# A two-stage convolution: the stages of neighbouring image pairs take turns on TensorE by halves

## What was changed

TensorE now does, for each q: stage 1 of image 0 of pair q+1; a wait for both halves of `z_lo` of pair q, then column half 0 of stage 2 of pair q (three matmuls); stage 1 of image 1 of pair q+1; column half 1 of stage 2 of pair q (six matmuls). VectorE, which did both z_lo of pair q+1 and then both y of pair q, now does z_lo of image 0, y of half 0, z_lo of image 1, y of half 1. ScalarE's order stays. The branches for kind "D" and the tile `z_raw`, which no instruction used, go. The number of matmuls and their operands stay as they are.

TensorE:

```diff
@@ -263,59 +261,51 @@
                 pe.wait_ge(first_split, 1)
                 pe.matmul(ps, x_hi[:, 0, 0, j], t_lo[:, 0, 0, :], start=False, stop=True)
 
-            def stage1(i, pair, first=False):
+            def stage1_wait(i, pair):
+                q = pair % PAIRS
+                pe.wait_ge(x_split, PAIRS * i + pair + 1)
+                if q % 2 == 0:
+                    pe.wait_ge(t_split, TURN * i + pair // 2 + 1)
+                    pe.wait_ge(t_raw_done, TURN * i + pair // 2 + 1)
+
+            def stage1_image(pair, a, units=range(2)):
                 q = pair % PAIRS
                 s, c = q % 2, q // 2
-                pe.wait_ge(x_split, PAIRS * i + pair + 1)
-                if first:
-                    first_unit()
-                elif q % 2 == 0:
-                    pe.wait_ge(t_split, TURN * i + pair // 2 + 1)
-                    pe.wait_ge(t_raw_done, TURN * i + pair // 2 + 1)
-                for a in range(2):
-                    for jc in range(1 if first and a == 0 else 0, 2):
-                        j = slice(jc * P, jc * P + P)
-                        mm = product(psz[:, s, a, jc, :], x_hi[:, s, a, j], x_lo[:, s, a, j],
-                                     x_raw[:, q, a, 1, j], c, 0)
-                    mm.then_inc(z_product, 1)
-
-            def stage2_data(i, q):
+                for jc in units:
+                    j = slice(jc * P, jc * P + P)
+                    mm = product(psz[:, s, a, jc, :], x_hi[:, s, a, j], x_lo[:, s, a, j],
+                                 x_raw[:, q, a, 1, j], c, 0)
+                mm.then_inc(z_product, 1)
+
+            def terms(q, out, taps, k, start, stop):
                 s, c = q % 2, q // 2
-                for a in range(2):
-                    pe.wait_ge(z_lo_done, 2 * PAIRS * i + 2 * q + a + 1)
-                    for ic in range(2):
-                        r = slice(ic * P, ic * P + P)
-                        mm = product(psy[:, s, a, ic, :], z_hi[:, s, 0, a, r], z_lo[:, s, 0, a, r],
-                                     z_raw[:, s, a, r], c, 1)
-                    mm.then_inc(y_product, 1)
-
-            def stage2_filter(i, q):
-                s, c = q % 2, q // 2
-                far, near = slice(0, H), slice(H, S)
-                pe.wait_ge(z_lo_done, 2 * PAIRS * i + 2 * q + 2)
-
-                def terms(ps, taps, k, start, stop):
-                    hi, lo = t_hi[:, c, 1, taps], t_lo[:, c, 1, taps]
-                    pe.matmul(ps, hi, z_hi[:, s, k, :, :], start=start, stop=False)
-                    pe.matmul(ps, lo, z_hi[:, s, k, :, :], start=False, stop=False)
-                    return pe.matmul(ps, hi, z_lo[:, s, k, :, :], start=False, stop=stop)
-
-                terms(psy[:, s, 0, :, :], near, 0, True, True).then_inc(y_product, 1)
-                terms(psy[:, s, 1, :, :], far, 0, True, False)
-                terms(psy[:, s, 1, :, :], near, 1, False, True).then_inc(y_product, 1)
-
-            stage1(0, 0, first=True)
+                ps, hi, lo = psy[:, s, out, :, :], t_hi[:, c, 1, taps], t_lo[:, c, 1, taps]
+                pe.matmul(ps, hi, z_hi[:, s, k, :, :], start=start, stop=False)
+                pe.matmul(ps, lo, z_hi[:, s, k, :, :], start=False, stop=False)
+                return pe.matmul(ps, hi, z_lo[:, s, k, :, :], start=False, stop=stop)
+
+            far, near = slice(0, H), slice(H, S)
+            pe.wait_ge(x_split, 1)
+            first_unit()
+            stage1_image(0, 0, range(1, 2))
+            stage1_image(0, 1)
             pe.wait_ge(t_split, 1)
             pe.wait_ge(t_raw_done, 1)
 
             def iteration(i, last):
+
+
                 for q in range(PAIRS):
-                    if not last or q + 1 < PAIRS:
-                        stage1(i, q + 1)
-                    if KINDS[q // 2] == "D":
-                        stage2_data(i, q)
-                    else:
-                        stage2_filter(i, q)
+                    ahead = not last or q + 1 < PAIRS
+                    if ahead:
+                        stage1_wait(i, q + 1)
+                        stage1_image(q + 1, 0)
+                    pe.wait_ge(z_lo_done, 2 * PAIRS * i + 2 * q + 2)
+                    terms(q, 0, near, 0, True, True).then_inc(y_product, 1)
+                    if ahead:
+                        stage1_image(q + 1, 1)
+                    terms(q, 1, far, 0, True, False)
+                    terms(q, 1, near, 1, False, True).then_inc(y_product, 1)
 
             with pe.Fori(0, ITERS - 1) as i:
                 iteration(i, False)
```

ScalarE and VectorE:

```diff
@@ -345,11 +335,7 @@
                 s = q % 2
                 for a in range(2):
                     act.wait_ge(z_product, 2 * PAIRS * i + 2 * pair + a + 1)
-                    if KINDS[q // 2] == "D":
-                        nc.scalar.copy(z_raw[:, s, a, :], backwards(psz[:, s, a, 1, :]))
-                        nc.scalar.copy(z_hi[:, s, 0, a, :], backwards(psz[:, s, a, 0, :])).then_inc(z_hi_done, 1)
-                    else:
-                        nc.scalar.copy(z_hi[:, s, :, a, :], psz[:, s, a, :, :]).then_inc(z_hi_done, 1)
+                    nc.scalar.copy(z_hi[:, s, :, a, :], psz[:, s, a, :, :]).then_inc(z_hi_done, 1)
 
             split_x(0, 0)
             split_x(0, 1)
@@ -420,37 +406,22 @@
                 nc.vector.tensor_tensor(x_lo[:, q % 2, :, :], x_raw[:, q, :, 0, :],
                                         x_hi[:, q % 2, :, :].bitcast(F32), ALU.subtract).then_inc(x_split, 1)
 
-            def split_z(i, pair):
-                q = pair % PAIRS
-                s = q % 2
-                for a in range(2):
-                    dve.wait_ge(z_hi_done, 2 * PAIRS * i + 2 * pair + a + 1)
-                    if KINDS[q // 2] == "D":
-                        nc.vector.tensor_tensor(z_lo[:, s, 0, a, :], backwards(psz[:, s, a, 0, :]),
-                                                z_hi[:, s, 0, a, :].bitcast(F32),
-                                                ALU.subtract).then_inc(z_lo_done, 1)
-                    else:
-                        nc.vector.tensor_tensor(z_lo[:, s, :, a, :], psz[:, s, a, :, :],
-                                                z_hi[:, s, :, a, :].bitcast(F32),
-                                                ALU.subtract).then_inc(z_lo_done, 1)
-
-            def finish_y(i, q):
+            def split_z(i, pair, a):
+                s = pair % 2
+                dve.wait_ge(z_hi_done, 2 * PAIRS * i + 2 * pair + a + 1)
+                nc.vector.tensor_tensor(z_lo[:, s, :, a, :], psz[:, s, a, :, :],
+                                        z_hi[:, s, :, a, :].bitcast(F32), ALU.subtract).then_inc(z_lo_done, 1)
+
+            def finish_y(i, q, a):
                 s = q % 2
                 scale = bias_bc[:, bass.ds(TURN * i + q // 2, 1)]
-                dve.wait_ge(y_stored[q], 16 * (i + 1))
-                if KINDS[q // 2] == "T":
+                if a == 0:
+                    dve.wait_ge(y_stored[q], 16 * (i + 1))
                     dve.wait_ge(side_landed[side_slot(q)], 16 * (i + 1))
-                for a in range(2):
-                    dve.wait_ge(y_product, 2 * PAIRS * i + 2 * q + a + 1)
-                    if KINDS[q // 2] == "D":
-                        nc.vector.scalar_tensor_tensor(out=y_out[:, q, a, :, :], in0=x_raw[:, q, a, :, :],
-                                                       scalar=scale, in1=backwards(psy[:, s, a, :, :]),
-                                                       op0=ALU.mult, op1=ALU.add).then_inc(y_done, 1)
-                    else:
-                        nc.vector.scalar_tensor_tensor(out=y_out[:, q, a, :, :],
-                                                       in0=x_side[:, side_slot(q), a, :, :],
-                                                       scalar=scale, in1=psy[:, s, a, :, :],
-                                                       op0=ALU.mult, op1=ALU.add).then_inc(y_done, 1)
+                dve.wait_ge(y_product, 2 * PAIRS * i + 2 * q + a + 1)
+                nc.vector.scalar_tensor_tensor(out=y_out[:, q, a, :, :], in0=x_side[:, side_slot(q), a, :, :],
+                                               scalar=scale, in1=psy[:, s, a, :, :],
+                                               op0=ALU.mult, op1=ALU.add).then_inc(y_done, 1)
 
             split_x(0, 0)
             split_x(0, 1)
@@ -460,7 +431,8 @@
             dve.wait_ge(t_hi_done, 1)
             nc.vector.tensor_tensor(t_lo[:, 0, 1, :], t_stage[:, 0, 1, :], t_hi[:, 0, 1, :].bitcast(F32),
                                     ALU.subtract).then_inc(t_split, 1)
-            split_z(0, 0)
+            for a in range(2):
+                split_z(0, 0, a)
 
             def iteration(i, last):
                 for q in range(PAIRS):
@@ -468,9 +440,10 @@
                         split_t(i, q // 2 + 1)
                     if not last or q + 2 < PAIRS:
                         split_x(i, q + 2)
-                    if not last or q + 1 < PAIRS:
```

(7 more changed lines are left out.)

## The program it belongs to

```python
hx = _implicit_filter(z, Xw1, ..., deltas)      # taps along one axis
hy = _implicit_filter(z, Yw1, ..., deltas)      # taps along the other
k = jnp.einsum('ijk,imk->ijmk', hx, hy)[0]
k = jnp.transpose(k, (2, 0, 1))
k_f = jnp.fft.rfft2(k, s=(512, 512)) / 512
u_f = jnp.fft.rfft2(x, s=(512, 512))
y = jnp.fft.irfft2(u_f * k_f, s=(512, 512))[..., :256, :256]
out = y + x * bias[:, None, None]
```

## Where the time went without the edit

| | before |
|---|---|
| median of 3 runs | 588.26 us (586.49 to 588.69) |
| profiled execution, its own time | 586.38 us |
| its span | 584.3 us |
| TensorE matmul busy | 576.6 us (99%) |
| VectorE busy | 474.2 us (81%) |
| ScalarE busy | 272.8 us (47%) |
| chain that ended last | TensorE 97%, VectorE 1%, DMA 1% |
| granted TensorE clock | 1.0 |

### Its profile

How to read it: one execution, slowest core, us unless ns; L and a number is a source line. 1 busy time by engine, 2 the same in 40 slices (tenths; PEclk the granted TensorE clock), 3 DMA queues, 4 the chain that set the end, 5 groups by cost and what they waited for, 6 DMA issues and landing times.

```text
span 584.3 us, 11699 instructions
## 1 busy us (share of the span) xinstructions
PE 576.6 (99%) x3782; PEld 518.1 (89%) x3783; DVE 474.2 (81%) x734; ACT 272.8 (47%) x521; POOL 0.2 (0%) x4
## 2 busy tenths in 40 slices
PE   8899999999999999999999999999999999999997
PEld 3799999999999999999999999999999999999996
DVE  5588888888888888888888888888888888888885
ACT  2545545545545545545445445445445444444441
POOL 0000000000000000000000000000000000000000
PEclk9999999999999999999999999999999999999999
DMA  5899999999999999999999999999999999999943
GB/s 193 265 407 413 414 414 413 413 415 416 414 411 398 382 380 386 393 393 385 389 385 377 411 384 379 401 378 371 400 380 399 400 379 382 391 378 403 391 163 144
DMA packets 73767, 218.98 MB, mean 375 GB/s; under 512 B 7456, under 2 KB 24608, under 8 KB 73760
## 3 DMA queue, kind: packets, MB, share of 16 engines
q1 hardware_dynamic: 73760, 218.89, 97.8%
HBM read 151.56 MB, written 67.31 MB: 375 GB/s over the span
## 4 chain that ended last, share of the span: by engine, by line
PE 97%; DVE 1%; DMA 1%; issue 0%; SPq 0%; ACT 0%; DVEq 0%
PE psz L253 19%; PE psy L299 15%; PE psy L301 15%; PE psy L300 15%; PE psz L252 10%; PE psz L251 10%; PE psz L250 10%; DMA t_stage<-filters_reversed 1%; PE psy L228 0%; DVE turns L393 0%; DMA filters_reversed<-grow 0%; DVE rest L399 0%; DVE whole L396 0%; DVE reduced L402 0%; DVE y_out L450 0%
## 5 line engine op out<-in xcount | busy, mean ns | idle before, releaser
L352 ACT CAST z_hi<-psz 128x512 fp32r<-128x512 f32 x256 | 150.2, 587 | 288.5 <-PE psz L253 288.5
L433 DVE TENSOR_TENSOR z_lo<-psz,z_hi 128x512 fp32r<-128x512 f32 x256 | 176.5, 690 | 81.0 <-ACT z_hi L352 81.0
L450 DVE SCALAR_TENSOR_TENSOR y_out<-x_side,bias_bc,psy 128x512 f32<-128x512 f32 x256 | 190.1, 743 | 14.6 <-PE psy L301 0.5
L253 PE MATMUL psz<-t_raw,x_raw 128*128 128x128 f32 x1022 | 196.3, 273 | 0.0
L250 PE MATMUL psz<-t_hi,x_hi 128*128 128x256 f32 x511 | 175.1, 343 | 0.0
L299 PE MATMUL psy<-z_hi,t_hi 128*128 128x512 f32 x384 | 162.3, 423 | 0.0
L253 PEld LDWEIGHTS psz<-t_raw,x_raw 128*128 128x128 f32 x1022 | 158.6, 191 | 0.0
L301 PE MATMUL psy<-z_lo,t_hi 128*128 128x512 f32 x384 | 150.7, 393 | 0.0
L300 PE MATMUL psy<-z_hi,t_lo 128*128 128x512 f32 x384 | 150.0, 390 | 0.0
L252 PE MATMUL psz<-t_hi,x_lo 128*128 128x256 f32 x511 | 144.7, 283 | 0.0
L251 PE MATMUL psz<-t_lo,x_hi 128*128 128x256 f32 x511 | 143.9, 282 | 0.0
(11 more groups left out here) (33 smaller groups left out, 35.8 us busy)
## 6 DMA issues: line engine op xcount, KB each, us to landing
x_raw<-x_dram SPq DMA_DIRECT2D x128, 512.0 KB, 8.2
x_side<-x_turned_dram SPq DMA_DIRECT2D x128, 512.0 KB, 9.1
out_dram<-y_out SPq DMA_DIRECT2D x128, 512.0 KB, 7.4
t_stage<-filters_reversed SPq DMA_DIRECT2D x63, 256.0 KB, 8.7
nets<-networks SPq DMA_DIRECT2D x2, 194.0 KB, 2.5
t_stage<-filters_reversed SPq DMA_DIRECT2D x2, 128.0 KB, 3.3
decay_sb<-decay SPq DMA_DIRECT2D x1, 128.0 KB, 2.8
filters_reversed<-grow SPq DMA_DIRECT2D x4, 32.0 KB, 1.9
```

What stands on the lines that cost most here:

```text
L253: return pe.matmul(ps[:, 0:H], raw, t_raw[:, c, f, :], start=False, stop=True)
L352: nc.scalar.copy(z_hi[:, s, :, a, :], psz[:, s, a, :, :]).then_inc(z_hi_done, 1)
L433: nc.vector.tensor_tensor(z_lo[:, s, :, a, :], psz[:, s, a, :, :], z_hi[:, s, :, a, :].bitcast(F32), ALU.subtract).then_inc(z_lo_done, 1)
L450: nc.vector.scalar_tensor_tensor(out=y_out[:, q, a, :, :], in0=x_side[:, side_slot(q), a, :, :], scalar=scale, in1=psy[:, s, a, :, :], op0 ...
```

## Measured

Slower: a run takes 0.63% more time than it did.

The changed kernel takes 591.46 us, the median of 6 runs (589.85 to 591.89), beside 587.21 us before in 6 runs (586.37 to 588.69). The ratio is 1.0063 with a 95% interval of 1.0043 to 1.0082: it is slower by 0.63%, about 3.7 us. The profiled execution spans 588.5 us, where that of before spanned 584.3 us.

What follows compares the result with a forecast made beforehand. TensorE, busy for 99% of the span, was taken to set the time: a pair stays at 4.39 us in the new order, and 0.5 us is added for both ends, giving 588.7 us, range 586.0 to 591.0.

Steps and rivals of the forecast that it cites:

- pieces of the old sequence summed to the same pair: TensorE, one pair: image 0 1.08, column half 0 0.77, image 1 1.08, column half 1 1.46, again 4.39 us.
- the step after an f32 matmul: TensorE: the step after a plain f32 matmul costs 0.08 us whichever line follows; four f32 groups per pair remain four.
- The ends: First and last pair: less cover for the first and last z_lo, 0.5 us added for both, an estimate.
- The bound for the end: Last pair: the last z_lo (1.59 us) has only column half 1 (1.46 us) above it, 0.13 us.
- The slack: Second z_lo of a pair, before the next pair's stage 2 needs it: 2.54 us stand between, leaving 0.95 us.
- The strongest way to slower: VectorE's alternation: late y delays second z_lo beyond 0.95 us; 0.1 us wait in 128 pairs, about 601 us; slower 0.10.

## Afterwards

### Why the forecast of no change missed by 0.6%

The forecast was 588.7 us with a range of 586.0 to 591.0 us and a chance of 0.86 for no change within 0.5%. The kernel took 591.46 us, a ratio of 1.0063 (1.0043 to 1.0082) to before: above the range, and beyond half a per cent in its likeliest value, though the interval reaches down to 0.43%.

**The main cause.** TensorE fills 99% of the span in both kernels, and the same 25 matmuls of a pair (16 of stage 1, 9 of stage 2) take it 4.413 us in the new order and 4.393 us in the old, with no wait in either. The 0.020 us times 128 pairs are 2.5 us, most of the 3.3 us by which the stretch from the first stage 1 matmul to the last matmul grew. The new order on TensorE alone, with VectorE as before, kept the 4.413 us and took 590.98 us beside 588.03 us, a ratio of 1.0056 (1.0041 to 1.0071). VectorE's new order alone left 4.393 us and took 588.03 us, a ratio of 1.0003 (0.9991 to 1.0014). Holding back ScalarE's cast so that it ran under stage 1 changed nothing, 4.413 us.

**The step that failed: pieces of the old sequence summed to the same pair.** The forecast cut the old timeline into 1.08, 0.77, 1.08 and 1.46 us, put them in another order and had 4.39 us again. A piece has no length of its own at that precision: the distance between two starts depends on what stands around them. Away from the step after an f32 matmul, the nine 512-column matmuls of stage 2 have steps of 228 to 236 ns in the old order and 227 ns for the last two; in the new one, in groups of three and six, none is below 228 ns. More digits would not have helped the sum, since the old pieces add up to 4.393 us in any order. It takes the new order itself to see the 20 ns, and many pairs of it (here 56), as one pair is read to 0.01 us only.

**It is not a price per turn.** A turn here is one change from stage 1 to stage 2 and back, and a unit is the four matmuls of stage 1 for half an image, three fp32r and one f32. The time doesn't grow with the number of turns: two cost 20 ns more than one, and three take what one takes. The sequence of the matmuls within one pair sets it. Measured per pair:

| units of stage 1 and matmuls of stage 2 in one pair | f32 matmul in a unit | us a pair |
|---|---|---|
| 4 units, 9 (before) | last | 4.3933 |
| 2 units, 3, 2 units, 6 (the change) | last | 4.4133 |
| 2 units, 6, 2 units, 3 (column halves exchanged) | last | 4.4133 |
| 1 unit, 3, 3 units, 6 | last | 4.4000 |
| 3 units, 3, 1 unit, 6 | last | 4.3867 |
| 2 units, 3, 1 unit, 3, 1 unit, 3 | last | 4.3933 |
| 4 units, 9 | second | 4.3800 |
| 2 units, 3, 2 units, 6 | second | 4.4000 |

The exchange of the column halves changes operands and PSUM banks but not the round of shapes, and kept the time. Why a given sequence has its time stays open: no run looked below the starts of the matmuls. All eight values are whole multiples of 6.67 ns, which looks like an engine that falls into step with a slow beat, but no run shows that.

**A price by columns alone leads to the same step.** The Trainium skill's page "TensorE: Matmul & The Clock Gate", section "Back-to-back issue gap", gives the spacing of matmuls by their columns: N / 2.4 + 2.5 ns for an isolated one, which is 216 ns for 512 columns, and about 131 ns for 512 columns in a sustained stream with weight loads. By either figure any order of the same matmuls takes the same time. The runs disagree by 20 ns a pair. The 216 ns agree with the 512-column bf16 matmuls at the start of the trace of before, but the fp32r ones of stage 2 stood 224 to 236 ns apart over all traces, and more behind an f32 matmul; the measurement decides.

**The ends were priced too low.** The forecast had 0.5 us for the start of the first pair and the end of the last, inside bounds of 1.08 us (start) and 0.13 us (end). The traces show 0.41 us up to the first stage 2, mainly the wait for z_lo of the first pair, and 0.38 us from the stage 2 of pair 126 on, together 0.8 us. The bound for the end counted the late z_lo alone: stage 2 of the last pair started 0.17 us late, and its first step after that wait took 0.34 us instead of 0.23 us. What makes up the other 0.10 us was not taken apart.

**What held.** The step after an f32 matmul costs 85 ns whichever stage follows (202 against 117 ns, 316 against 231 ns), and there are still four a pair. TensorE doesn't wait for z_lo in the steady pairs. The slack was priced well: VectorE's timeline in the changed kernel is

```profile
303.50 0.69 DVE L412 TENSOR_TENSOR z_lo<-psz,z_hi 128x512 fp32r<-128x512 f32 x1 [0.51 <-ACT z_hi L338]
304.27 0.75 DVE L422 SCALAR_TENSOR_TENSOR y_out<-x_side,bias_bc,psy 128x512 f32<-128x512 f32 x1
...
306.14 0.68 DVE L412 TENSOR_TENSOR z_lo<-psz,z_hi 128x512 fp32r<-128x512 f32 x1
...
307.91 0.69 DVE L412 TENSOR_TENSOR z_lo<-psz,z_hi 128x512 fp32r<-128x512 f32 x1 [0.43 <-ACT z_hi L338]
```

The second z_lo of a pair is done at 304.19 and is needed at 305.15, 0.96 us later, where 0.95 us was forecast. In the pair that begins at 304.07 the two z_lo start 2.07 and 3.84 us in, where 2.07 and 3.83 us were forecast. The forecast had the second y end 5.26 us into the pair, which is where the next instruction starts; by its record it ended 5.34 us in before and 5.37 us in after, and no matmul waited for it. The strongest way to slower that was named, VectorE's alternation holding back z_lo in every pair, didn't come: TensorE waits for z_lo at the ends alone. The kernel became slower for a reason that wasn't named.

### What to carry to other kernels

When one engine is busy for 99% of the span, its period is to be taken over many rounds of the loop (here 56) and not from one, since a reorder can cost or save 10 or 20 ns a pair with no wait anywhere. Here an interleave of two stages on TensorE bought nothing, as the operands were already on time, and it thinned the cover at both ends; but where one is wanted, a few splits are worth a try, as here the pair moved between 4.38 and 4.41 us with the same matmuls. A correlation of step lengths with another engine's work is a suspicion, and a run that moves that work tests it.

### What the runs showed of the hardware

The repeated sequences of matmuls had a fixed period here, the same to 0.1 ns over 56 pairs and with different orders of work on VectorE and ScalarE, and it depended on the order of the matmuls: 4380.0 to 4413.3 ns for the same 25. A 512-column fp32r step with its own weights took 224 to 236 ns by its place in the sequence, and about 85 ns more after an f32 matmul. The f32 matmul second in its unit instead of last saved 13.3 ns a pair.

TensorE's clock rose from 1.2 to 2.4 GHz at a moment that differed between executions with the same start, between 4.42 and 9.84 us over eleven traces. TensorE had been almost without a pause since its first matmul at 1.19 us in the two traces of before and after. The first stage 1 matmul came up to 1.84 us later for it (17.80 against 19.64 us), more than the ends of this change cost. The page "TensorE: Matmul & The Clock Gate" of the Trainium skill, section "Part 1: The HAM clock gate (the "warmup" mystery)", says that one kernel shows a different number of slow matmuls from run to run. The traces agree, with the full clock from 4.59 us in the one of before and from 7.63 us in the one after, whose TensorE program up to there is the same.
